# A limit of two weight chunks in flight for the first five loads, and the identity loaded on ScalarE's queue

## The chip, the cores and the metric

The program runs on the 8 cores of one Trainium2 chip. The cores exchange nothing: two cores work on each of the four batch elements, and each writes one half of its result (128 of 256 rows). The metric is the device time of the slowest core in microseconds (us). Lower is better.

## The reference

Six blocks follow one another on x (4 batch elements, 256 tokens, 256 features), each behind a layer norm:

```
x = L0_attn_x
x = x + 0.5 * _L0_ffn_ref(_layernorm(x, axis=-1), L0_ffn_gate_w, L0_ffn_W1, ...)
x = x + _L0_attn_ref(_layernorm(x, axis=-1), L0_attn_w_atten, L0_attn_w_proj)
x = x + 0.5 * _L0_ffn_ref(_layernorm(x, axis=-1), L0_ffn_gate_w, L0_ffn_W1, ...)
x = x + 0.5 * _L1_ffn_ref(_layernorm(x, axis=-1), L1_ffn_W, L1_ffn_gate_w, L1_ffn_A, L1_ffn_B)
x = x + _L1_attn_ref(_layernorm(x, axis=-1), L1_attn_Wq, L1_attn_Wk, L1_attn_Wv, L1_attn_Wo)
x = x + 0.5 * _L1_ffn_ref(_layernorm(x, axis=-1), L1_ffn_W, L1_ffn_gate_w, L1_ffn_A, L1_ffn_B)
```

The change lies in the first block, a mixture of 16 experts with 176 hidden units each and a shared one with 352:

```
weights, indices = _gate(xt, gate_w)
combine = jnp.einsum('tk,tke->te', weights, jax.nn.one_hot(indices, E, dtype=weights.dtype))
h1 = jnp.einsum('td,eid->tei', xt, W1)
h3 = jnp.einsum('td,eid->tei', xt, W3)
g = jax.nn.silu(h1) * h3 * combine[:, :, None]
y = jnp.einsum('tei,edi->td', g, W2)
z = jax.nn.silu(xt @ Ws1.T) * (xt @ Ws3.T) @ Ws2.T
```

`_gate` takes a sigmoid of the scores, keeps 2 of 4 groups of experts and 4 experts within them, and scales their scores to a sum of 1.

## The kernel before

Every core keeps its batch element in SBUF, as two tiles of 128 tokens. All hidden units of the expert block, the shared ones first, are cut into CH = 25 chunks of 128 (SC = 3 shared chunks, w0 to w2, and 22 routed ones). A chunk of weights is 128 x 768 in f32 (384 KB): 256 columns each for W1, W3 and W2. SP loads it into one of STAGES = 10 buffers (`scratch`, line 1320). It is split in two bf16 parts: ScalarE rounds it to `w_hi` (line 1354), GpSimd subtracts this from the f32 values and writes `w_lo` in three instructions, one per 256 columns (line 1340). Chunk 1 alone is split by VectorE (lines 1371 and 1375). The second expert block uses the same parts again and loads nothing.

TensorE multiplies hidden chunks with xT in the products hi x hi, hi x lo and lo x hi (`up`, line 520), and the gated chunk with W2 in the same manner (`down`, line 555). Between them ScalarE takes the silu (line 469), VectorE multiplies (lines 347, 349 and 354), ScalarE rounds the result (line 478) and VectorE takes its low part (line 361). From chunk 3 on a chunk is multiplied by the weights of the routing, `comb`, which VectorE computes in some 20 small operations (lines 393 to 438), with the first gated chunks placed between them by hand.

Every engine runs its instructions in the order written, and so does each DMA queue's issuing engine:

- SP issues both x tiles, the identity (the first 144 columns of `cf`, line 1315), w0, the gate weights, w1 to w9; and each later chunk when the buffer of the chunk ten ahead of it has been split. Then the remaining constants and weights.
- ScalarE loads a table, copies twice the identity to `ident2` (line 452), rounds w0, copies xT to bf16 (line 458), rounds w2 and w3, takes the sigmoid of the scores (line 463), loads the table of silu (line 464), rounds w4, and then alternates silu, rounding of results and rounding of w5 and later chunks.
- VectorE does the layer norm (lines 236 to 250), the copies of xT (334), `w_hi` of chunk 1, xT's low part (339), `w_lo` of chunk 1, and then the routing.
- TensorE runs 11 products of zeros (WARM_START, line 277), the transposes of the normalised x (line 293), `add_x` (2 x times the identity into the output's accumulator, line 506), the products of chunk 0 with the routing's logits (line 515) between them, and then the other chunks in turn.

`moe[0]` is the first expert block, `moe[1]` the second. `ld_w[c]` counts the landings in buffer c, 16 for one load.

Of the kernel before, what the change touches and what calls it, by code (L numbers as in the profile page):

```python
# [27 lines left out]
NT = SEQ // P  # L28
# [6 lines left out]
CH = SC + E * I // P  # L35
CW = 3 * D
STAGES = 10
EARLY = 4
BY_VECTOR = 1
WARM_LN = {1: 6, 2: 11, 3: 10, 4: 10, 5: 4}  # L40
WARM_START = 11
WARM_COPY = 1
WARM_ROPE = 3, 2, 4, 4
WARM_MARK = 2, 4, 6
# [31 lines left out]
FIRST = CF["ones"][0]  # L76
# [45 lines left out]
def build(nc, x_in, gate_in, wall_in, wmisc_in, cf_in, cb_in, out):  # L122
    with ExitStack() as ctx:
# [21 lines left out]
        cf = sb("cf", CF_N)  # L145
# [11 lines left out]
        zeros = AQ[:, 0:P + 512]  # L157
# [40 lines left out]
        ld_x, ld_ident = [sem(f"ld_x{q}") for q in range(NT)], sem("ld_ident")  # L198
        warm_up, vector_split = sem("warm_up"), sem("vector_split")
        ld_w = [sem(f"ld_w{s}") for s in range(STAGES)]  # L200
        w_hi_done, w_lo_done = sem("w_hi_done"), sem("w_lo_done")

        moe = [Sems(ctx, nc, 2 * k, f"moe{k}", MOE_SEMS) for k in range(2)]
# [68 lines left out]
        def keep_warm(products, ps=bank[0], src=w_hi):  # L272

            for _ in range(products):
                nc.tensor.matmul(ps, src[:, 0:P], src[:, P:P + 512], start=True, stop=True)  # L277

        def ln_tensor(pe, S, psT, n=NT):
            warm = WARM_LN.get(S.place, 0)  # L280
            keep_warm(warm)

            for k in range(KT):
                for q in range(n):
                    part = xn[:, q * D + k * P:q * D + (k + 1) * P]
                    if k == 0:
                        pe.wait_ge(S["xn"], q + 1)
                    if S is moe[1]:
                        pe.wait_ge(S["xn"], NT + q + 1)
                        tp = nc.tensor.matmul(tile(psT[k], q, P), part, root_diagonal[q], start=True, stop=True,  # L290
                                              skip_group_check=True)
                    else:
                        tp = nc.tensor.transpose(tile(psT[k], q, P), part, ident)
                tp.then_inc(S["tp"], 1)
            if warm:
                keep_warm(WARM_COPY)

# [148 lines left out]
        def moe_scalar(act, S, split):  # L446
# [17 lines left out]
            nc.scalar.preload_act_table(ACT.Silu)  # L464
            split(range(EARLY, EARLY + 1))

# [30 lines left out]
        def moe_tensor(pe, S):  # L497
            lag = LAG[moe.index(S)]

            def add_x():  # L500

                for q in range(NT):
                    pe.wait_ge(ld_x[q], 16)
                pe.wait_ge(ident2_set, 1)
                for q in range(NT):
                    nc.tensor.matmul(psY[q], ident2, tile(x, q), start=True, stop=False, skip_group_check=True)

            ln_tensor(pe, S, moe_psT)

            def logits():  # L510
                pe.wait_ge(S["xtf"], KT)
                pe.wait_ge(ld_gate, 16)
                for q in range(NT):
                    for k in range(KT):
                        mm = nc.tensor.matmul(tile(psG, q, E), xT(q, k), tile(gate, k, E), start=(k == 0), stop=(k == KT - 1))
                mm.then_inc(S["logits"], 1)

            def product(c, m, k, w, xs, first=False, last=False):
                at = slice(c * CW + m * D + k * P, c * CW + m * D + (k + 1) * P)
                return nc.tensor.matmul((h1(c), h3(c))[m], w[:, at], xs[:, k * SEQ:(k + 1) * SEQ], start=first, stop=last,  # L520
                                        skip_group_check=(c == 0))

            def first_up():

                for k in range(KT):
                    pe.wait_ge(S["xhi"], k + 1)
                    for w, done in ((w_hi, w_hi_done), (w_lo, w_lo_done)):
                        for m in range(2):
                            pe.wait_ge(done, 1 if w is w_hi else m + 1)
                            product(0, m, k, w, xT_hi, first=(m == k == 0 and w is w_hi))  # L530
                logits()
                for k in range(KT):
                    pe.wait_ge(S["xlo"], k + 1)
                    for m in range(2):
                        mm = product(0, m, k, w_hi, xT_lo, last=(k == KT - 1))
                mm.then_inc(S["up"], 1)

            def up(c):
                is_split(pe, c, 2)
                if c >= SLOTS:  # L540
                    pe.wait_ge(S["h_free"], c - SLOTS + 1)
                for m in range(2):
                    for k in range(KT):
                        for w, xs in ((w_hi, xT_hi), (w_hi, xT_lo), (w_lo, xT_hi)):
                            mm = product(c, m, k, w, xs, first=(k == 0 and w is w_hi and xs is xT_hi),
                                         last=(k == KT - 1 and w is w_lo))
                mm.then_inc(S["up"], 1)

            def down(c):
                is_split(pe, c)  # L550
                pe.wait_ge(S["glo"], c + 1)
                at, s = slice(c * CW + 2 * D, (c + 1) * CW), c % G_SLOTS
                for q in range(NT):
                    for n, (g, w) in enumerate(((ghi_s, w_hi), (ghi_s, w_lo), (glo_s, w_hi))):
                        mm = nc.tensor.matmul(psY[q], tile(g[s], q, P), w[:, at],  # L555
                                              start=(S is moe[1] and c == n == 0),
                                              stop=(c == CH - 1 and n == 2), skip_group_check=True)
                    if c == CH - 1:
                        mm.then_inc(S["y"], 1)
                if c < CH - 1:  # L560
                    mm.then_inc(S["down"], 1)

            if S is moe[0]:
                add_x()
            first_up()
            for c in range(CH):
                if c:
                    up(c)
                if S is moe[1] and c == 2:
                    pe.wait_ge(rope["x_new"], NT)  # L570
                if S is moe[0] and SC <= c < 2 * SC:
                    down(c - SC)
                if c == COMB_AT[moe.index(S)]:
                    pe.wait_ge(S["comb"], 1)
                    for q in range(NT):
                        mm = nc.tensor.transpose(tile(psC, q, P), tile(comb, q, P), ident)  # L576
                    mm.then_inc(S["combT"], 1)
                if c >= lag and not (S is moe[0] and c - lag < SC):
                    down(c - lag)
            for c in range(CH - lag, CH):  # L580
                down(c)
# [729 lines left out]
        @block.sync  # L1311
        def _(sp):
            for q in range(NT):
                sp.dma_start(tile(x, q), x_in[q * P:(q + 1) * P, :]).then_inc(ld_x[q], 16)
            sp.dma_start(cf[:, 0:FIRST], cf_in[:, 0:FIRST]).then_inc(ld_ident, 16)
            for c in range(CH):
                if c >= STAGES:

                    is_split(sp, c - STAGES)
                sp.dma_start(w_stage[c % STAGES], wall_in[c]).then_inc(ld_w[c % STAGES], 16)  # L1320
                if c == 0:
                    sp.dma_start(gate[:, :], gate_in).then_inc(ld_gate, 16)
            sp.dma_start(cf[:, FIRST:], cf_in[:, FIRST:]).then_inc(ld_cf, 16)
            sp.dma_start(cb[:, :], cb_in).then_inc(ld_cb, 16)
            sp.dma_start(wm[:, :], wmisc_in).then_inc(ld_wm, 16)
            sp.wait_ge(lora[1]["x_new"], 1)
            sp.dma_start(out, x_own).then_inc(st_out, 16)
            sp.wait_ge(st_out, 16)
# [19 lines left out]
        @block.scalar  # L1348
        def _(act):
            def split(chunks):  # L1350
                for c in chunks:
                    if c < CH and c != BY_VECTOR:
                        act.wait_ge(ld_w[c % STAGES], 16 * (c // STAGES + 1))
                        nc.scalar.activation(w_hi[:, c * CW:(c + 1) * CW], w_stage[c % STAGES], ACT.Copy).then_inc(w_hi_done, 1)  # L1354

            moe_scalar(act, moe[0], split)
            rope_scalar(act, rope)
            moe_scalar(act, moe[1], lambda chunks: None)
            nc.scalar.preload_act_table(ACT.Exp)
            lora_scalar(act, lora[0], NT)  # L1360
            mark_scalar(act, mark)
            take_x(act, lora[1], 1, mark, [(x_own, mark_core.psP[0])])
            lora_scalar(act, lora[1], 1)
# [113 lines left out]
```

## Time and profile before

| | us |
|---|---|
| median of 3 runs | 206.23 |
| lowest, highest of the runs | 205.69, 228.07 |
| profiled execution, its own time | 206.15 |
| its span, slowest core (cores 4 and 6) | 204.3 |
| spans of the other cores | 202.4 to 203.6 |

| engine | busy us | share of the span |
|---|---|---|
| TensorE, matmul | 182.3 | 89% |
| VectorE | 132.9 | 65% |
| ScalarE | 104.4 | 51% |
| GpSimd | 63.4 | 31% |

The span runs from the first to the last instruction of a core; the profiled time has 1.85 us around it. Core 6 is the one that the page shows. The first expert block takes the time up to about 64 us, the second one from about 106 to 157. Weight loads fill the first 40 us and a last large load the time to some 54 us. A row of an engine's timeline gives its start, its duration, the line, the operation, output<-input with shapes, and in brackets the idle time just before it with what ended it.

### The profile page before, as it was taken

The page shows a single profiled execution, that of the slowest core. Times are in us where ns is not written, and L with a number is a line of the kernel's source. Part 1 is how long each engine was busy: PE and PEld are TensorE (multiplying, and loading weights), DVE is VectorE, ACT ScalarE, POOL GpSimd, SP SyncE. Part 2 cuts the span into 40 slices and gives each one's busy share as a digit, 9 for nine tenths or more (in the row PEclk, how much of TensorE's full clock was granted, in tenths as well). Part 3 has the DMA queues.
Part 4 walks back from the last instruction along what each step waited for, and adds up shares of the span by engine and source line. Part 5 has one row for each costly group of instructions (what it writes and reads, how often), then busy time and mean ns, then how long its engine had stood idle before and what let it go on. Part 6 is the DMA issues. An engine that isn't in the chain of part 4 may idle for free.

```text
span 204.3 us, 4248 instructions; the slowest of 8 cores (202.4 to 204.3 us)
## 1 busy us (share of the span) xinstructions
PE 182.3 (89%) x1601; PEld 139.7 (68%) x1601; DVE 132.9 (65%) x374; ACT 104.4 (51%) x245; POOL 63.4 (31%) x97
## 2 busy tenths in 40 slices
PE   7686899999998999898989999999999988898772
PEld 2464778888885455576659888888887746357540
DVE  2658286757658579997266639554656578878652
ACT  2379397776534177996335326233344103669410
POOL 0579999999950114000010000000000104700010
PEclk9999999999999999999799999999999999999997
DMA  5999976799000000000000000000000000000000
GB/s 99 277 290 349 331 245 203 207 287 282 18 0 0 3 0 3 2 3 0 0 3 2 0 3 0 3 0 0 5 0 0 3 0 0 0 0 3 3 0 27
DMA packets 4772, 13.54 MB, mean 66 GB/s; under 512 B 656, under 2 KB 1296, under 8 KB 4624
## 3 DMA queue, kind: packets, MB, share of 16 engines
q1 hardware_dynamic: 4752, 13.27, 21.9%
q8 instruction: 13, 0.21, 0.4%
q14 instruction: 7, 0.06, 0.1%
HBM read 13.14 MB, written 0.13 MB: 65 GB/s over the span
## 4 chain that ended last, share of the span: by engine, by line
PE 61%; DVE 19%; ACT 9%; DMA 4%; issue 3%; SPq 1%; POOL 0%; ACTq 0%; DVEq 0%
PE pp L520 28%; PE pp L555 15%; DMA scratch<-in_wall 4%; ACT scratch L721 3%; PE pp L277 2%; ACT scratch L730 2%; DVE scratch L687 2%; PE pp L842 2%; PE pp L973 2%; DVE nmax L681 1%; DVE xn L252 1%; PE pp L787 1%; DVE stats L236 1%; PE pp L757 1%; PE pp L800 1%
## 5 line engine op out<-in xcount | busy, mean ns | idle before, releaser
L520 PE MATMUL pp<-xT_hi,w_hi 128*128 128x256 bf16 x200 | 53.9, 273 | 1.4 <-DVE w_lo L1375 0.5
L520 PE MATMUL pp<-xT_hi,w_lo 128*128 128x256 bf16 x200 | 54.0, 273 | 0.3 <-POOL w_lo L1340 0.3
L520 PE MATMUL pp<-xT_lo,w_hi 128*128 128x256 bf16 x200 | 53.5, 272 | 0.0
L1340 POOL TENSOR_TENSOR w_lo<-scratch,w_hi 128x256 bf16<-128x256 f32 x72 | 49.7, 727 | 3.2 <-ACT w_hi L1354 3.2
L270 POOL TENSOR_TENSOR lnt<-lnt 128x2 f32<-128x2 f32 (+1 forms) x6 | 4.1, 690 | 116.4 <-DVE lnt L242 116.4
L469 ACT ACTIVATE silu<-pp 128x256 f32<-128x256 f32 x50 | 18.7, 378 | 30.9 <-PE pp L520 30.9
L349 DVE TENSOR_TENSOR QKT<-silu,pp 128x256 f32<-128x256 f32 x44 | 18.4, 419 | 23.0 <-ACT silu L469 22.8
L555 PE MATMUL pp<-w_hi,ghi 128*128 128x256 bf16 x100 | 27.2, 272 | 3.4 <-DVE glo L361 3.4
L555 PE MATMUL pp<-w_hi,glo 128*128 128x256 bf16 x100 | 27.3, 273 | 0.0
L555 PE MATMUL pp<-w_lo,ghi 128*128 128x256 bf16 x100 | 27.2, 272 | 0.0
L478 ACT ACTIVATE ghi<-g 128x256 bf16<-128x256 f32 x50 | 20.6, 411 | 13.0 <-DVE g L354 10.5
L361 DVE TENSOR_TENSOR glo<-g,ghi 128x256 bf16<-128x256 f32 x50 | 24.5, 490 | 0.4
L354 DVE TENSOR_TENSOR g<-QKT,pp 128x256 f32<-128x256 f32 x44 | 18.2, 413 | 8.1 <-PE pp L576 8.1
L520 PEld LDWEIGHTS pp<-xT_hi,w_hi 128*128 128x128 bf16 x200 | 19.4, 98 | 5.0 <-ACT xT_hi L458 0.8
L1354 ACT ACTIVATE w_hi<-scratch 128x768 bf16<-128x768 f32 x24 | 19.9, 835 | 4.6 <-DMA scratch<-in_wall 4.6
L520 PEld LDWEIGHTS pp<-xT_hi,w_lo 128*128 128x128 bf16 x200 | 19.6, 98 | 3.0 <-POOL w_lo L1340 0.8
L520 PEld LDWEIGHTS pp<-xT_lo,w_hi 128*128 128x128 bf16 x200 | 19.5, 99 | 2.2
L721 ACT ACTIVATE scratch<-pp,nmax 128x256 f32<-128x256 f32 (+1 forms) x48 | 17.5, 492 | 3.0 <-DVE nmax L681 3.0
L277 PE MATMUL pp<-w_hi 128*128 128x512 bf16 x71 | 18.1, 379 | 0.0
L681 DVE TENSOR_REDUCE nmax<-pp 128x4 f32<-128x1024 f32 (+1 forms) x12 | 12.4, 1038 | 2.8 <-PE pp L787 2.6
L555 PEld LDWEIGHTS pp<-w_hi,ghi 128*128 128x128 bf16 x100 | 9.8, 98 | 5.6 <-issue 2.7
L800 PE MATMUL pp<-cf,scratch 128*128 128x128 f32 x80 | 12.0, 279 | 1.6 <-DVE scratch L687 1.5
(189 smaller groups left out, 287.8 us busy)
## 6 DMA issues: line engine op xcount, KB each, us to landing
scratch<-in_wall SPq DMA_DIRECT2D x25, 384.0 KB, 7.3
wm<-in_wmisc SPq DMA_DIRECT2D x1, 2312.0 KB, 14.1
cf<-in_const_f SPq DMA_DIRECT2D x1, 353.0 KB, 4.7
x<-in_x SPq DMA_DIRECT2D x2, 128.0 KB, 2.9
cb<-in_const_bf SPq DMA_DIRECT2D x1, 224.0 KB, 5.5
out<-x_own SPq DMA_DIRECT2D x1, 128.0 KB, 2.0
cf<-in_const_f SPq DMA_DIRECT2D x1, 72.0 KB, 3.4
gate<-in_gate SPq DMA_DIRECT2D x1, 16.0 KB, 4.8
```

The costliest lines, as they stand in the source:

```text
L277: nc.tensor.matmul(ps, src[:, 0:P], src[:, P:P + 512], start=True, stop=True)
L349: nc.vector.tensor_tensor(u_s[n % (2 * SLOTS)], silu_s[n % SLOTS], h3(n), ALU.mult).then_inc(S["h_free"], 1)
L354: nc.vector.tensor_tensor(g_s[n % SLOTS], u_s[n % (2 * SLOTS)], psC, ALU.mult).then_inc(S["g"], 1)
L361: nc.vector.tensor_tensor(glo_s[s], g_s[n % SLOTS], ghi_s[s], ALU.subtract).then_inc(S["glo"], 1)
L469: nc.scalar.activation(silu_s[n % SLOTS], h1(n), ACT.Silu).then_inc(S["silu"], 1)
L478: nc.scalar.activation(ghi_s[n % G_SLOTS], g_s[n % SLOTS], ACT.Copy).then_inc(S["ghi"], 1)
L520: return nc.tensor.matmul((h1(c), h3(c))[m], w[:, at], xs[:, k * SEQ:(k + 1) * SEQ], start=first, stop=last, skip_group_check=(c == 0))
L555: mm = nc.tensor.matmul(psY[q], tile(g[s], q, P), w[:, at], start=(S is moe[1] and c == n == 0), stop=(c == CH - 1 and n == 2), skip_group ...
L681: nc.vector.tensor_reduce(m, src.rearrange("p a (c k) -> p a c k", c=2), axis=AX, op=ALU.max, negate=True).then_inc(S["nmax"], 1)
L721: e = nc.scalar.activation(Pr[q][:, (2 * a + c) * nk:(2 * a + c + 1) * nk], psS[q][:, a * 512 + c * nk:a * 512 + (c + 1) * nk], ACT.Exp, b ...
L1340: nc.gpsimd.tensor_tensor(w_lo[:, at], tile(w_stage[c % STAGES], m), w_hi[:, at], ALU.subtract).then_inc(w_lo_done, 1)
L1354: nc.scalar.activation(w_hi[:, c * CW:(c + 1) * CW], w_stage[c % STAGES], ACT.Copy).then_inc(w_hi_done, 1)
```

## The change

- SP no longer loads the identity. ScalarE issues this load as the first instruction of its program.
- Before w1, SP waits until both x tiles have landed. Before each chunk c from 2 to 5 (ALONE = 5) it waits until chunk c - 2 has landed. w6 to w9 are issued without a wait, later chunks as before.
- In the first expert block `add_x` stands ahead of the transposes, and three products of zeros (WARM_WEIGHTS) take its old place ahead of chunk 0's products.

```
+ALONE = 5
+WARM_WEIGHTS = 3
...
+            if S is moe[0]:
+                add_x()
             ln_tensor(pe, S, moe_psT)
...
             if S is moe[0]:
-                add_x()
+                keep_warm(WARM_WEIGHTS, src=zeros)
             first_up()
...
                 sp.dma_start(tile(x, q), x_in[q * P:(q + 1) * P, :]).then_inc(ld_x[q], 16)
-            sp.dma_start(cf[:, 0:FIRST], cf_in[:, 0:FIRST]).then_inc(ld_ident, 16)
             for c in range(CH):
+                if c == 1:
+                    for q in range(NT):
+                        sp.wait_ge(ld_x[q], 16)
+                elif 2 <= c <= ALONE:
+                    sp.wait_ge(ld_w[c - 2], 16)
                 if c >= STAGES:
...
+            nc.scalar.dma_start(cf[:, 0:FIRST], cf_in[:, 0:FIRST]).then_inc(ld_ident, 16)
             moe_scalar(act, moe[0], split)
```

SP's program from the first load on, before; `x`, `cf`, `scratch` and `gate` are the destinations, and the waits are those of the first instruction of a row:

```order
L1314 DMA x<-in_x 128x256 x2
L1315 DMA cf<-in_const_f 128x144
L1320 DMA scratch<-in_wall 128x768
L1322 DMA gate<-in_gate 128x32
L1320 DMA scratch<-in_wall 128x768 x9
L1320 DMA scratch<-in_wall 128x768 [waits w_lo_done]
```

The same place of SP's program in the changed kernel:

```order
L1318 DMA x<-in_x 128x256 x2
L1328 DMA scratch<-in_wall 128x768
L1330 DMA gate<-in_gate 128x32
L1328 DMA scratch<-in_wall 128x768 [waits ld_x1,ld_x0]
L1328 DMA scratch<-in_wall 128x768 [waits ld_w0]
L1328 DMA scratch<-in_wall 128x768 [waits ld_w1]
L1328 DMA scratch<-in_wall 128x768 [waits ld_w2]
L1328 DMA scratch<-in_wall 128x768 [waits ld_w3]
L1328 DMA scratch<-in_wall 128x768 x4
L1328 DMA scratch<-in_wall 128x768 [waits w_lo_done]
```

The load of `cf` is gone from here, w1 to w5 each carry a wait on a landing, and the four loads behind them carry none.

TensorE's program behind the opening products of zeros, before; line 293 are the transposes, line 506 is `add_x`, line 520 the products of chunk 0:

```order
L277 MATMUL pp<-AQ 128x512 x10
L293 MATMUL pp<-cf,xn 128x128 [waits moe0_xn,ld_ident]
L293 MATMUL pp<-cf,xn 128x128 [waits moe0_xn]
L293 MATMUL pp<-cf,xn 128x128 x2
L506 MATMUL pp<-x,ident 128x256 [waits ident2_set,ld_x1,ld_x0]
L506 MATMUL pp<-x,ident 128x256
L520 MATMUL pp<-xT_hi,w_hi 128x256 [waits w_hi_done,moe0_xhi]
```

The same place of TensorE's program in the changed kernel, where `AQ` holds the zeros:

```order
L279 MATMUL pp<-AQ 128x512 x10
L508 MATMUL pp<-x,ident 128x256 [waits ld_x1,ident2_set,ld_x0,ld_ident]
L508 MATMUL pp<-x,ident 128x256
L295 MATMUL pp<-cf,xn 128x128 [waits moe0_xn] x2
L295 MATMUL pp<-cf,xn 128x128 x2
L279 MATMUL pp<-AQ 128x512 x3
L524 MATMUL pp<-xT_hi,w_hi 128x256 [waits w_hi_done,moe0_xhi]
```

`add_x` moved from behind the transposes to ahead of them, and three products of zeros stand between the transposes and chunk 0.

## Rows read from the trace of the kernel before

**Rows 1.** The page: the chain that ended last, by line

```profile
PE pp L520 28%; PE pp L555 15%; DMA scratch<-in_wall 4%; ACT scratch L721 3%; PE pp L277 2%; ACT scratch L730 2%; DVE scratch L687 2%; PE pp L842 2%; PE pp L973 2%; DVE nmax L681 1%; DVE xn L252 1%; PE pp L787 1%; DVE stats L236 1%; PE pp L757 1%; PE pp L800 1%
```

**Rows 2.** That chain in order of time, core 6: start us, us, what

```profile
1.63 0.42 SPq L1315
...
3.99 8.21 DMA scratch<-in_wall
...
12.22 0.84 ACT w_hi L1354
...
14.47 0.84 ACT w_hi L1354
...
15.68 0.42 DVE g L347
...
19.24 0.42 DVE g L347
...
21.25 0.81 PE pp L555 x6
...
27.26 0.82 PE pp L555 x6
```

**Rows 3.** Line 1320, core 6: landing of w0, w3 and w4

```profile
DMA to landing us min/median/max: 5.0/5.0/5.0
...
DMA to landing us min/median/max: 8.2/8.2/8.2
...
DMA to landing us min/median/max: 9.4/9.4/9.4
```

**Rows 4.** Cores: us from first to last instruction, mean granted TensorE clock

```profile
core 0: 202.9 us, clock 0.994
...
core 6: 204.3 us, clock 0.987
```

**Rows 5.** A stretch of core 6: length, engines' busy us, PEclk, DMA, GB/s

```profile
64.50:105.80 41.30, 37.15 (x351) 23.88 (x349) 29.91 (x63) 24.81 (x61) 4.66 (x5) 0.96 0.01 2
```

**Rows 6.** Line 1320, loads issued between 25 and 38 us: cores 1, 4, 6

```profile
DMA to landing us min/median/max: 3.8/4.3/5.3
...
DMA to landing us min/median/max: 3.5/3.9/4.4
...
DMA to landing us min/median/max: 3.3/4.0/4.6
```

**Rows 7.** Timeline of core 6, first 12 us

```profile
1.25 4.03 PE L277 MATMUL pp<-AQ 128*128 128x512 bf16 x11 [1.25 <-DVE AQ L1378]
...
2.10 0.43 SPq L1320 DMA_DIRECT2D scratch<-in_wall  x1
...
5.01 0.31 ACT L452 ACTIVATE ident<-cf 128x128 f32<-128x128 f32 x1 [3.01 <-DMA cf<-in_const_f]
...
6.96 0.78 PE L293 MATMUL pp<-cf,xn 128*128 128x128 f32 x4 [1.68 <-DVE xn L250]
...
7.57 1.03 PE L506 MATMUL pp<-x,ident 128*128 128x256 f32 x4
...
10.86 0.94 DVE L1375 TENSOR_TENSOR w_lo<-scratch,w_hi 128x768 bf16<-128x768 f32 x1
```

**Rows 8.** Line 1314, the two loads of x: cores 1 and 6

```profile
DMA to landing us min/median/max: 2.2/2.9/3.7
...
DMA to landing us min/median/max: 2.3/2.9/3.4
```

**Rows 9.** Timeline of ScalarE, core 6, w5 and the third silu

```profile
16.46 1.56 ACT L1354 ACTIVATE w_hi<-scratch 128x768 bf16<-128x768 f32 x2
17.93 0.36 ACT L469 ACTIVATE silu<-pp 128x256 f32<-128x256 f32 x1
```

**Rows 10.** Timeline of core 6: GpSimd's long stretch; TensorE at the last chunk

```profile
11.76 47.42 POOL L1340 TENSOR_TENSOR w_lo<-scratch,w_hi 128x256 bf16<-128x256 f32 x69 [1.44 <-ACT w_hi L1354]
...
59.35 0.27 PE L520 MATMUL pp<-xT_hi,w_hi 128*128 128x256 bf16 x1
```

## The prediction

> **What bounds the kernel now.** I read the page's chain first. The two matmul lines of the expert blocks alone own 43% of it [rows 1]. From 27.3 us on these run without a gap through the first block, so a change in the first 20 us can only move the point at which that dense stretch begins. The chain in order of time says what sets this point [rows 2]. After the fourth weight chunk (w3; chunks count from w0) is issued at 3.99 us, 8.21 us pass until it has landed at 12.20. ScalarE then rounds it (12.22), takes the routing scores, loads a table, rounds w4 (14.47, 2.25 behind w3) and gives the first silu. VectorE gates the first chunk with it at 15.68 and works through the routing, TensorE goes on at 21.25 and is dense from 27.26. The start is thus w3's landing plus a fixed train of work.
>
> Next I read how long the loads take. w0 needs 5.0 us from issue to landing, w3 8.2, w4 9.4 [rows 3]: each stands behind more loads on one queue. Issued at 2.10, 3.99 and, 0.45 later, 4.45, they land at about 7.1, 12.2 and 13.9: one chunk per 1.7 us.
>
> The profiled execution took 206.15 us; its slowest span is 204.3, so 1.85 lie around it. The median of the runs shown is 206.23, 0.08 above. Core 6 sets the span, core 0 ends 1.4 us sooner [rows 4]. On core 6 the mean granted clock is 0.96 between 64.5 and 105.8 us [rows 5], so part of what parts the cores arises far behind the change; I leave that as it is.
>
> **What two loads in flight cost.** The trace shows this state itself: after 25 us a load is issued every 2 us as a buffer comes free, and with about two in flight one takes 3.3 to 4.6 us on core 6, median 4.0; core 4's median is 3.9, core 1's 4.3 with a longest of 5.3 [rows 6]. I take 4.0 us, core 6's median; the ends are 3.3 (the shortest there) and 5.0 (w0 today). Two loads per 4.0 us are one per 2.0 us, slower than today's 1.7. So the change does not raise the pace: it gives the first chunks a head start, which later chunks use up.
>
> The Trainium skill ("DMA: Bandwidth & Descriptors", section "Anatomy of one DMA — SWDGE (gpsimd) path") puts a DMA at some 2.0 us fixed plus its bytes at 436 GB/s, fitted on another issuing path. For a chunk of 384 KB that would be about 2.9 us, an estimate from that page; no load in rows 6 came below 3.3. By it w3 would land near 9.4 us and the kernel gain some 2 us.
>
> **The sum, on core 6.**
> - *Identity off SP's queue.* Its issue filled 1.63 to 2.05 us [rows 2], w0's 2.10 on [rows 7]; w0 moves up by 0.47, to 1.63. On ScalarE it costs about the same 0.4 us, ahead of that engine's first table load; its next work waited until 5.01 for the identity [rows 7]. Cost 0, hidden by that wait; uncovered it would be 0.4.
> - *w0* lands at 1.63 + 4.0 = 5.6 (today 7.1).
> - *w1* now waits on both x tiles. The second x load is issued at 1.15; loads of x take 2.3 and 3.4 us on core 6, 2.2 and 3.7 on core 1 [rows 8]. I take 2.3, core 6's own shorter one: 3.45, so w1 is issued at 3.5 and lands at 7.5. Behind it on SP stand only loads.
> - *w2* is issued when w0 is in: 5.65, lands 9.65 (today some 10.8: GpSimd takes it up at 11.76 [rows 10], about 0.9 behind the landing, since the rounding between them takes 0.84 [rows 2]). *w3* follows w1: 7.55, lands 11.55 instead of 12.20: **0.65 us sooner**.
> - *w4* follows w2: lands 13.7. ScalarE is ready for it at 14.47 - 0.65 = 13.8. Cost 0, but only 0.1 to spare.
> - *w5* follows w3: lands 15.6; ScalarE took w5 at 16.46 [rows 9], now 15.8. Cost 0. w6 is issued behind it without a wait and lands one chunk later, 1.2 to 1.7 us: 16.8 to 17.3, against a wish at about 16.5. That can hold the silu for the third chunk (17.93 [rows 9]) by 0.3 to 0.8; VectorE uses it at 19.24 in the routing train [rows 2], 1 us after it is ready, which covers this.
> - *add_x ahead of the transposes.* Its 1.03 us stood behind them [rows 7]; now they begin after it. The transposes waited for xn until 6.96 while the opening matmuls end at 5.28, so on core 6 it fits the gap. Where x comes sooner it holds the transposes by up to 0.6 us. The three warming products take at most 3 x 4.03/11 = 1.1 us [rows 7], at least nothing, since PE waits there for w0's rounding. Both delay only the first chunk's products and the logits; the logits ended near 11 us and are read behind w3's rounding, now at 12.4. Cost 0; without that cover up to 1.7.
> - *GpSimd.* It makes the low weight parts from w2 on in one unbroken stretch, 11.76 to 59.18 [rows 10], and TensorE comes to the last chunk at 59.35 [rows 10], needing two of that chunk's three parts, ready 0.7 before 59.18: 0.9 of slack. Its start follows w2: 9.65 + 0.9 = 10.6, or 1.15 sooner, so the end stays clear of TensorE's gain of 0.65.
>
> Sum: 206.15 - 0.65 = **205.5 us**.
>
> **Rivals.**
> 1. *No gain.* The break-even is a load of about 4.25 us: there w3 lands at 3.5 + 2 x 4.25 + 0.1 = 12.1 and w4 at 1.63 + 3 x 4.25 + 0.1 = 14.5, both today's times. Core 1's median is 4.3; or a late second x (4.85 on core 1) shifts w1 and w3 by 1.3. So the limit does not bring the chunks sooner at all: 206.2, within 205.9 and 206.6.
> 2. *The limit is the new wait: slower.* At 4.7 us a load, w3 lands at 13.0 (+0.8) and w4 at 15.8, where ScalarE stands ready at 15.3; the first silu is 1.4 us late and the whole train with it: 207.5. At 5.0 us it is +2.3, 208.4. For it: w0 takes 5.0 today, with 8 cores starting together, and on core 1 a paced load reaches 5.3 [rows 6]. Against it: w0's 5.0 has four others behind it on the queue.
>    The Trainium skill's "Rules for kernel authors" on the same page stands on this side: issue a DMA early and wait on it late, so that its fixed cost overlaps; here SP itself would sit out that cost before it issues the next load. The trace agrees in part: nine loads in flight deliver at one per 1.7 us, two at one per 2.0.
> 3. *Loads are as short as the shortest, 3.3 us.* Then w1 lands at 6.8 and w3 at 10.15, 2.05 sooner; w4 at 11.7 is in time; GpSimd starts 2.5 sooner. VectorE's low part of w1, ending at 11.80 [rows 7], moves up with x and w1 and does not bind. 204.1. For it: core 6's shortest paced load; against it: the medians of all cores shown, 3.9 and more.
>
> **How the numbers follow.** Chances: my forecast (loads 3.7 to 4.15 us) 0.45, no gain 0.25, slower 0.18, the quick case 0.12. The likeliest's own range is 204.9 to 205.9. The range for 8 in 10 takes in all of the middle and most of both ends: 204.2 to 207.4. A measurement of this kernel tells some 2% from no change, 4.1 us. Gaining that needs w3 at 8.1 us, below what two loads of 3.3 give; losing it needs loads of 5.6 us three times running on the slowest core. So 0.02 each, and 0.96 within.
>
> **What would show it.** Loads of line 1328 issued in steps of about 2 us up to w5, each with 3.3 to 5 us to landing; ScalarE's rounding of w3 at about 11.6 and the score near 12.4; GpSimd's long stretch beginning near 10.6; no wait of ScalarE on w4 longer than 0.3; TensorE dense from about 26.6. I am wrong if loads take over 4.25 us, if ScalarE waits on w5 or w6 in place of w3, or if TensorE's clock falls in a longer gap between the first chunks, which would take VectorE's place as what ends last.

## The result and the profile after

| | before | after |
|---|---|---|
| median of the runs, us | 206.69 | 211.48 |
| lowest, us | 205.69 | 209.34 |
| profiled execution, its own time, us | 206.15 | 212.76 |
| its slowest span, us | 204.3 (cores 4, 6) | 210.9 (core 4) |

The time rose: the ratio is 1.0225, with a 95% interval of 1.0174 to 1.0275. All ratios are formed from the executions that count as fast and all medians from every one, and the profiled execution of after, the longest of its four, counts as slow (1.6% above the lowest), so its core 4 shows the strong form of the loss. Spans and granted clocks of the cores after (answers to [rows 4]):

```profile
core 0: 204.2 us, clock 0.986
...
core 3: 206.6 us, clock 0.987
core 4: 210.9 us, clock 0.969
...
core 6: 203.4 us, clock 0.994
core 7: 206.4 us, clock 0.986
```

One core decides the time here. On core 6, where [rows 2] and [rows 7] were read, the span is even 0.9 shorter than before. Which core is the slowest changes: in the four executions of after it is 4, 2, 6 and 7. A change that costs nothing on one core and 6.6 us on another has to be read on the slowest one, and priced for the worst of eight.

The page of after, core 4: busy times, granted clock in 40 slices of 5.3 us, data rate in the same slices, the share of the chain, and two of the costliest groups, GpSimd's low weight parts and ScalarE's rounding of the weights:

```profile
PE 187.0 (89%) x1604; PEld 142.3 (67%) x1604; DVE 134.3 (64%) x374; ACT 104.8 (50%) x245; POOL 63.3 (30%) x97
...
PEclk9999759999999999999799999999999999999997
...
GB/s 112 188 146 279 295 299 250 154 197 399 189 0 0 3 0 0 5 0 3 0 0 5 0 3 0 0 3 0 3 2 0 3 0 0 0 0 3 3 0 26
...
PE 61%; DVE 17%; DMA 9%; ACT 8%; issue 3%; POOL 0%; SPq 0%; ACTq 0%; DVEq 0%
...
L1348 POOL TENSOR_TENSOR w_lo<-scratch,w_hi 128x256 bf16<-128x256 f32 x72 | 49.5, 725 | 10.0 <-ACT w_hi L1362 10.0
...
L1362 ACT ACTIVATE w_hi<-scratch 128x768 bf16<-128x768 f32 x24 | 20.1, 838 | 9.5 <-DMA scratch<-in_wall 9.5
```

Between 5.3 and 15.8 us the queue moves 188 and 146 GB/s; before, core 6's page has 277 and 290 in its second and third slices. ScalarE waits 9.5 us for chunks (4.6 before, core 6), GpSimd 10.0 us for rounded ones (3.2 before, core 6), and the granted clock shows a 7 and a 5 near 21 to 32 us. So there are late weights, a late GpSimd and a slower TensorE; which of them set the time is read below.

The chain of core 4 in order of time (answers to [rows 2]; columns: start us, us, what):

```profile
1.14 2.91 DMA x<-in_x
4.13 4.49 DMA scratch<-in_wall
8.63 4.32 DMA scratch<-in_wall
13.34 7.42 DMA scratch<-in_wall
20.79 0.84 ACT w_hi L1362
...
24.80 1.44 PE pp L559 x6
26.24 2.56 PE pp L524 x12
...
33.59 0.81 PE pp L559 x6
34.40 1.31 PE pp L524 x12
```

The first row is the second x tile, the next three are w1, w3 and w6. w3 is in at 12.95 (forecast 11.55; before, 11.97 on this core and 12.20 on core 6), and then the chain does not leave the queue as it did before: it goes on to w6, which lands at 20.76. TensorE starts again at 24.80 and then needs 2.56 us for twelve products that take 1.31 later on. The same two restarts on core 4 before:

```profile
21.00 0.82 PE pp L555 x6
...
27.01 0.81 PE pp L555 x6
```

The first restart is 3.8 us later (24.80 for 21.00), the second 6.6 later (33.59 for 27.01), which is the whole loss of the span. So on this core the late weights cost 3.8 us, by way of the routing, and the slower products between the two restarts 2.8 more.

From issue to landing on core 4, the loads w0, w3, w4, w5 and w6 (line 1328; answers to [rows 3]):

```profile
DMA to landing us min/median/max: 5.5/5.5/5.5
...
DMA to landing us min/median/max: 4.3/4.3/4.3
...
DMA to landing us min/median/max: 4.0/4.0/4.0
...
DMA to landing us min/median/max: 6.0/6.0/6.0
...
DMA to landing us min/median/max: 7.4/7.4/7.4
```

They were issued at 1.62, 8.63, 10.75, 12.97 and 13.34, so w5 landed at 19.0 and w6 at 20.8; before, core 4 had issued these two at 5.12 and 5.83 and had them at 14.5 and 15.7. The same on all cores: w5 lands at 15.8 to 19.0 (14.5 to 15.3 before) and w6 at 17.7 to 20.8 (15.4 to 16.6). The three cores with the latest w6 (7, 3 and 4: 19.3, 19.8, 20.8) are the three with the longest spans (206.4, 206.6, 210.9).

The late landings on core 4 follow a stretch in which its queue moved hardly anything, though w5 to w9 had been issued at 12.97 to 14.77 (stretches of 1 us; the last two columns are DMA share and GB/s):

```profile
14.00:15.00 1.00, 0.60 (x6) 0.29 (x3) 0.90 (x6) 1.00 (x1) 1.00 (x2) 1.00 0.09 37
15.00:16.00 1.00, 0.74 (x7) 0.68 (x8) 0.23 (x2) 0.99 (x3) 0.83 (x2) 1.00 0.36 40
```

Before, no stretch of 1 us from 6 to 16 us on this core has under 220 GB/s. Core 3 of after has 52 and 22 in the same place, core 0 has 209 and 147. Why the queue stands nearly still there is not shown.

ScalarE on core 4 (answers to [rows 9]; in brackets the idle time before a row): the rounding of w3, w5 and w6, and the third silu; then two rows from further on.

```profile
12.98 0.84 ACT L1362 ACTIVATE w_hi<-scratch 128x768 bf16<-128x768 f32 x1 [1.37 <-DMA scratch<-in_wall]
...
19.01 0.85 ACT L1362 ACTIVATE w_hi<-scratch 128x768 bf16<-128x768 f32 x1 [1.70 <-DMA scratch<-in_wall]
20.79 0.84 ACT L1362 ACTIVATE w_hi<-scratch 128x768 bf16<-128x768 f32 x1 [0.93 <-DMA scratch<-in_wall]
21.54 0.37 ACT L471 ACTIVATE silu<-pp 128x256 f32<-128x256 f32 x1
...
28.84 0.39 ACT L471 ACTIVATE silu<-pp 128x256 f32<-128x256 f32 x1 [3.31 <-PE pp L524]
32.48 0.42 ACT L480 ACTIVATE ghi<-g 128x256 bf16<-128x256 f32 x1 [3.26 <-DVE g L356]
```

The third silu stands behind w5 and w6 in ScalarE's program and runs at 21.54, where core 6 had it at 17.93 before (core 4 at 17.70). VectorE has placed its third gating inside the routing, so `comb` comes at 23.66 on core 4 (20.10 before) and TensorE idles:

```profile
24.80 0.37 PE L559 MATMUL pp<-w_hi,ghi 128*128 128x256 bf16 x1 [4.18 <-DVE glo L363]
```

What the gap does to the clock, on core 4 (columns: stretch, length, busy us and count of PE, PEld, DVE, ACT and POOL, granted clock, DMA share, GB/s):

```profile
13.00:17.00 4.00, 3.08 (x27) 2.27 (x25) 1.75 (x10) 3.69 (x7) 3.40 (x6) 1.00 0.49 153
...
21.00:25.00 4.00, 0.20 (x2) 0.17 (x3) 2.39 (x8) 3.84 (x9) 4.00 (x7) 0.86 1.04 306
25.00:29.00 4.00, 4.00 (x20) 2.76 (x19) 0.46 (x1) 0.69 (x2) 4.00 (x7) 0.50 1.00 299
```

In the row 25 to 29 TensorE is busy throughout but does 20 matmuls at a granted 0.50, the lower level of 1.2 GHz, right behind the stretch in which it did two; before, the same stretch of core 4 has 1.00 throughout and TensorE was busy for all of 21 to 25; its row 25 to 29 was

```profile
25.00:29.00 4.00, 3.60 (x34) 3.02 (x33) 3.05 (x9) 3.20 (x8) 4.00 (x7) 1.00 0.95 291
```

The slow TensorE is what ScalarE waits for at 28.84, and so the rounding of later chunks is late as well. GpSimd, core 4 and then core 6 (answers to [rows 10]):

```profile
33.71 31.69 POOL L1348 TENSOR_TENSOR w_lo<-scratch,w_hi 128x256 bf16<-128x256 f32 x45 [3.94 <-ACT w_hi L1362]
```

```profile
27.76 31.42 POOL L1348 TENSOR_TENSOR w_lo<-scratch,w_hi 128x256 bf16<-128x256 f32 x45 [0.33 <-ACT w_hi L1362]
```

With the same 45 parts still to do, core 4 begins 6 us later than core 6 and ends at 65.40 in place of 59.18. But TensorE does not wait for it. It comes to the last chunk on core 4 at

```profile
65.68 0.27 PE L524 MATMUL pp<-xT_hi,w_hi 128*128 128x256 bf16 x1
```

which is 0.28 behind the end of GpSimd's last part, and was 0.17 behind it on core 6 before [rows 10]; from 20 us to the end of the block none of TensorE's waits on this core is put down to GpSimd. So the loss runs through the routing and TensorE, and GpSimd is late beside them. The first block of core 4 ends at 70.7 (64.1 before): all 6.6 us of the span's loss lie there, and the later blocks take what they took.

### The profile page after: what moved, and what is told of

The parts are those of the page before. It is cut to its first block, busy times and chain, and to the rows that moved or that the text cites. A ratio compares the mean times of both kernels' runs of the same rounds, so it can differ in the third digit from the quotient of the medians.

```text
span 210.9 us, 4255 instructions; the slowest of 8 cores (203.4 to 210.9 us)
## 1 busy us (share of the span) xinstructions
PE 187.0 (89%) x1604; PEld 142.3 (67%) x1604; DVE 134.3 (64%) x374; ACT 104.8 (50%) x245; POOL 63.3 (30%) x97
## 4 chain that ended last, share of the span: by engine, by line
PE 61%; DVE 17%; DMA 9%; ACT 8%; issue 3%; POOL 0%; SPq 0%; ACTq 0%; DVEq 0%
PE pp L524 28%; PE pp L559 15%; DMA scratch<-in_wall 8%; ACT scratch L725 2%; PE pp L279 2%; ACT scratch L734 2%; DVE scratch L691 2%; PE pp L846 2%; PE pp L977 2%; DVE nmax L685 1%; DMA x<-in_x 1%; DVE xn L254 1%; PE pp L791 1%; DVE stats L238 1%; PE pp L761 1%
## 5 line engine op out<-in xcount | busy, mean ns | idle before, releaser
L524 PE MATMUL pp<-xT_hi,w_hi 128*128 128x256 bf16 x200 | 54.7, 277 | 1.7 <-POOL w_lo L1348 0.7
L524 PE MATMUL pp<-xT_hi,w_lo 128*128 128x256 bf16 x200 | 54.8, 276 | 0.4 <-POOL w_lo L1348 0.3
L524 PE MATMUL pp<-xT_lo,w_hi 128*128 128x256 bf16 x200 | 54.2, 276 | 0.0
L471 ACT ACTIVATE silu<-pp 128x256 f32<-128x256 f32 x50 | 18.8, 380 | 32.3 <-PE pp L524 32.3
L559 PE MATMUL pp<-w_hi,ghi 128*128 128x256 bf16 x100 | 27.8, 278 | 6.6 <-DVE glo L363 6.6
L351 DVE TENSOR_TENSOR QKT<-silu,pp 128x256 f32<-128x256 f32 x44 | 18.5, 420 | 22.8 <-ACT silu L471 22.8
L559 PE MATMUL pp<-w_hi,glo 128*128 128x256 bf16 x100 | 27.8, 278 | 0.0
L559 PE MATMUL pp<-w_lo,ghi 128*128 128x256 bf16 x100 | 27.8, 278 | 0.0
L480 ACT ACTIVATE ghi<-g 128x256 bf16<-128x256 f32 x50 | 20.6, 412 | 14.0 <-DVE g L356 11.5
L363 DVE TENSOR_TENSOR glo<-g,ghi 128x256 bf16<-128x256 f32 x50 | 26.2, 524 | 0.4
L524 PEld LDWEIGHTS pp<-xT_hi,w_lo 128*128 128x128 bf16 x200 | 19.8, 99 | 3.5 <-POOL w_lo L1348 0.9
L524 PEld LDWEIGHTS pp<-xT_lo,w_hi 128*128 128x128 bf16 x200 | 19.8, 100 | 2.6
L685 DVE TENSOR_REDUCE nmax<-pp 128x4 f32<-128x1024 f32 (+1 forms) x12 | 12.4, 1041 | 2.8 <-PE pp L791 2.6
```

What stands on the lines that cost most here:

```text
L351: nc.vector.tensor_tensor(u_s[n % (2 * SLOTS)], silu_s[n % SLOTS], h3(n), ALU.mult).then_inc(S["h_free"], 1)
L363: nc.vector.tensor_tensor(glo_s[s], g_s[n % SLOTS], ghi_s[s], ALU.subtract).then_inc(S["glo"], 1)
L471: nc.scalar.activation(silu_s[n % SLOTS], h1(n), ACT.Silu).then_inc(S["silu"], 1)
L480: nc.scalar.activation(ghi_s[n % G_SLOTS], g_s[n % SLOTS], ACT.Copy).then_inc(S["ghi"], 1)
L559: mm = nc.tensor.matmul(psY[q], tile(g[s], q, P), w[:, at], start=(S is moe[1] and c == n == 0), stop=(c == CH - 1 and n == 2), skip_group ...
L685: nc.vector.tensor_reduce(m, src.rearrange("p a (c k) -> p a c k", c=2), axis=AX, op=ALU.max, negate=True).then_inc(S["nmax"], 1)
```

## The experiments

Each ratio is against the kernel before, measured beside the run; its medians were 206.01, 206.13 and 206.16.

| run | what it is | median us | ratio, 95% interval |
|---|---|---|---|
| rest_only | all of the change but SP's waits | 206.15 | 0.9996, 0.9968 to 1.0025 |
| limit_only | SP's waits alone | 211.56 | 1.0257, 1.0181 to 1.0333 |
| alone3 | limit up to w3 | 208.6 | 1.0116, 1.0064 to 1.0168 |
| xwait_only | only the wait on x | 207.52 | 1.0077, 1.0049 to 1.0105 |
| warm_gaps | after, warm products in the gaps | 209.06 | 1.0108, 1.0061 to 1.0156 |
| three | three in flight up to w5 | 207.71 | 1.0085, 1.0052 to 1.0118 |
| early3 | rest_only, EARLY = 3 | 206.5 | 1.0013, 0.9984 to 1.0043 |
| after_early3 | after, EARLY = 3 | 209.25 | 1.0147, 1.0103 to 1.0191 |
| alone9 | limit up to w9 | 210.23 | 1.0228, 1.0182 to 1.0274 |
| no_xwait | after without the wait on x | 210.54 | 1.0230, 1.0187 to 1.0273 |
| rest_warm | rest_only, warm products in the gaps | 206.3 | 1.0006, 0.9982 to 1.0030 |

**Which part costs.** rest_only takes SP's waits out of the changed kernel, as shown; limit_only puts the same lines, with ALONE = 5, into the kernel before and nothing else.

```
-                if c == 1:
-                    for q in range(NT):
-                        sp.wait_ge(ld_x[q], 16)
-                elif 2 <= c <= ALONE:
-                    sp.wait_ge(ld_w[c - 2], 16)
```

> The changed kernel without SP's waits (identity on ScalarE's queue, add_x early, three warming products stay). Theory A, the limit starves the queues (w5 and w6 land 1.4 to 4 us later than before, w7 to w10 after them): the loss goes, 205.5 to 207 us, w6 lands at 15.5 to 16.6 us. Theory B, the new order on TensorE and the identity's queue lose the time (gaps, lower granted clock): 209 us or more, as in the changed kernel.

> The kernel before with SP's waits alone (x tiles before w1, chunk c - 2 before chunks 2 to 5). Theory A: the whole loss, 209 to 212 us, w6 landing at 17.5 us or later. Theory B: about 206 us.

Measured: 0.9996 and 1.0257. In limit_only w6 lands at 16.8 to 20.2 (expected 17.5 or later). The waits carry the whole loss; the identity on ScalarE's queue, `add_x` ahead of the transposes and the three products of zeros cost and give nothing that can be measured. In rest_only w0 is issued at 1.61, 0.5 sooner than before, but lands at 6.6 to 7.8 (6.9 to 7.6 before): the head start on the queue is not kept.

**How far the limit reaches.** alone3 and alone9 change one number of the changed kernel; alone9 also takes away the burst of w6 to w9 behind w5.

```
-ALONE = 5
+ALONE = 3
```

> The changed kernel with ALONE = 3: only w1, w2 and w3 wait, and w4 to w9 are issued right behind w3, from about 8 us on. Theory A (what costs is that w6 is issued only at 12.4 to 13.9 us, after w3 has landed): w6 issued near 9.5 us lands by 15.5 to 17, ScalarE does not wait for it, 206 to 207.5 us. Theory C (the wait on x and the slow first two loads cost the time already): 208.5 us or more.

```
-ALONE = 5
+ALONE = 9
```

> The changed kernel with ALONE = 9: the limit of two in flight holds for all ten buffers. If the delay of w5 to w9 comes from the burst of five loads issued together behind w3 (each shares the queues with the others), w6 now lands by 18.5 us, ScalarE waits less, and the time falls to 208.5 to 210.5. If it comes from the pace of two in flight alone (one chunk per 2 us), w6 is issued at w4's landing near 14.7 and lands at 18 to 19, w9 near 24.5, as late as now or later: 211 to 213.5.

Measured: 1.0116 with the limit up to w3, 1.0225 up to w5, 1.0228 up to w9. In alone3 w6 is issued at 9.2 to 10.5 and yet lands at 17.4 to 19.9, hardly sooner than in after, and the time is 208.6. So Theory A, by which only w6's late issue costs, missed on both counts: the waits ahead of w2 and w3 alone keep w6 late. What alone3 is spared is a longer gap: TensorE's gap that begins at 20 to 22 us is 1.9 on seven cores, as on most cores before, and the granted clock stays at 1.00 from 21 to 29 us there. Only on core 5, the slowest, it is 2.45, followed by 0.67.

In alone9 w5 has one load behind it in place of four and takes 3.1 to 4.0 us, where after has 3.6 to 6.0; so the burst does lengthen w5. But w6 still lands at 17.8 to 18.8, and the shortage moves on: w8 lands at 21.6 to 22.8 and w9 at 23.8 to 26.8 (17.5 to 18.8 and 18.6 to 19.7 before). The median of 210.23 lies in the band expected for the burst, while w9 lands where the pace of two in flight puts it; the ratio shows no gain. Data rates in two stretches of core 4, alone9 first, then the kernel before (same columns as above):

```profile
13.00:17.00 4.00, 2.46 (x21) 1.72 (x19) 2.57 (x13) 3.56 (x6) 3.79 (x7) 1.00 0.79 194
17.00:21.00 4.00, 2.12 (x18) 1.69 (x18) 3.13 (x13) 2.73 (x6) 3.85 (x7) 1.00 0.81 215
```

```profile
13.00:17.00 4.00, 2.90 (x26) 2.14 (x25) 2.57 (x16) 3.71 (x7) 4.00 (x7) 1.00 1.00 320
```

Two in flight move 194 and 215 GB/s here, the deep queue 320. Without the burst the first chunks behind the limit come sooner, the later ones later, and the ratio is the same. The pace of two in flight thus costs the time with the burst and without it.

**The wait on x, and one load more in flight.** Three edits of the changed kernel: xwait_only keeps the wait on x alone, no_xwait all but that, three lets one load more into flight.

```
-ALONE = 5
+ALONE = 1
```

> The changed kernel with ALONE = 1: w1 waits for both x tiles, nothing behind it waits. Theory A: 205.5 to 207 us, since from 4 us on all loads stand in the queue; w3 lands at 11.5 to 12.5. Theory C: 208.5 us or more.

```
-                if c == 1:
-                    for q in range(NT):
-                        sp.wait_ge(ld_x[q], 16)
-                elif 2 <= c <= ALONE:
+                if 2 <= c <= ALONE:
```

> The changed kernel without the wait on x ahead of w1; chunks 2 to 5 keep theirs. w1 is issued at 2.5 instead of 3.6 to 4.3 us. If the start of w1 carries through the pairs (w1, w3, w5), w3 lands 0.5 to 1.5 us sooner than in the changed kernel, w6 is issued 0.5 to 1.5 sooner, and the time is 208.5 to 210.5; w0 may land later, since w1 then shares the queues with it. If the chunk waits alone carry the loss: 211 or more.

```
-                elif 2 <= c <= ALONE:
-                    sp.wait_ge(ld_w[c - 2], 16)
+                elif 3 <= c <= ALONE:
+                    sp.wait_ge(ld_w[c - 3], 16)
```

> The changed kernel with three chunks in flight: chunk c of 3 to 5 waits for chunk c - 3. Theory A: w3 is issued at w0's landing (about 7 us), w5 at w2's (about 10), w6 at about 10.5 and lands near 16, ScalarE waits for it 0.5 at most: 206.5 to 208 us, between the wait on x alone (207.5) and the two in flight (211). If w5 and w6 are late because the queue pair or the memory is slow there and not because they are issued late: 210 or more.

Measured: 1.0077 for the wait on x alone, 1.0085 with three in flight behind it, 1.0230 with two in flight and no wait on x. The wait on x issues w1 at 3.8 to 4.6 in place of 2.6 in rest_only, and costs some 1.5 us where a deep queue follows; 207.52 lies between the bands of both theories. It adds nothing that shows to a limit of two, which costs the same with and without it. Nor does a limit of three show a cost beyond the wait on x, though its w9 lands at 21.0 to 22.6 (19.2 to 21.1 in xwait_only). So the step from three in flight to two is where the time is lost. In no_xwait w3 lands at 11.5 to 12.9 and w6 is issued 0.5 to 0.6 sooner than in after, as expected, without a gain. The chain of its core 0 is that of after:

```profile
2.55 5.96 DMA scratch<-in_wall
8.53 4.01 DMA scratch<-in_wall
13.40 8.48 DMA scratch<-in_wall
21.90 0.84 ACT w_hi L1359
...
24.58 1.44 PE pp L559 x6
26.02 2.56 PE pp L524 x12
```

w1 is issued 1.6 us sooner than in after and still lands at 8.5 (8.6 on core 4 of after). Here the last load on the chain is w7, issued at 13.40 behind w5 and w6. This execution is of ordinary length (210.45, median 210.54), and its clock falls behind the gap as on core 4 of after (columns as above):

```profile
21.00:25.00 4.00, 0.42 (x3) 0.32 (x4) 2.27 (x7) 2.98 (x7) 4.00 (x8) 0.74 1.02 287
25.00:29.00 4.00, 4.00 (x20) 2.76 (x19) 0.87 (x2) 1.23 (x2) 3.91 (x6) 0.50 0.95 320
```

**How much of it is the clock.** In warm_gaps the changed kernel gets four and eight products of zeros behind the `up` of chunks 3 and 4, ahead of the first gated chunks' products, where TensorE idles; rest_warm puts four and five there in rest_only.

```
+WARM_GAPS = {3: 4, 4: 8}
...
+                if S is moe[0] and c in WARM_GAPS:
+                    keep_warm(WARM_GAPS[c], ps=bank[4], src=zeros)
```

> The changed kernel with 4 products of zeros behind the up products of chunk 3 and 8 behind those of chunk 4, into a bank that is free there: TensorE is busy in the gaps in which it waits for VectorE's first two low parts. If a share of the loss is the lower granted clock behind these gaps (0.50 on core 4 between 25 and 29 us), the granted clock stays near 1.00 there and the time falls by 1 to 2 us, to 209 to 210. If the late chunks alone cost the time, 210.5 to 212.

> Without SP's waits, and with 4 and 5 products of zeros behind the up products of chunks 3 and 4. In the kernel before two of eight cores lose their clock between 9 and 21 us (0.50 to 0.94). If that ever sets the slowest core, 205 to 205.8; if GpSimd's unbroken stretch sets the end of the first block on every core, 205.8 to 206.5, no change.

Measured: 1.0108 where after has 1.0225, and 1.0006 without the limit. The stretch behind the gap on core 3, after and then warm_gaps:

```profile
25.00:29.00 4.00, 4.00 (x28) 3.17 (x27) 0.00 (x0) 0.83 (x2) 4.00 (x7) 0.72 1.00 288
```

```profile
25.00:29.00 4.00, 3.85 (x36) 3.47 (x37) 0.82 (x3) 1.23 (x2) 4.00 (x7) 1.00 1.00 327
```

The clock stays at 1.00, and 36 matmuls are done where 28 were. The weights are no sooner in this run (on core 3 w5 is rounded at 18.72, 18.50 in after, and w7 lands at 22.5, 21.0 in after); TensorE starts again 1.5 us later there and has made this up by 31 us, so the two spans are equal. This parts the loss in two: by the ratios about half is the clock that falls behind the longer gap, the rest the late weights. The intervals leave room on either side of a half; core 4 of after has 2.8 of 6.6 us. The kernel without the limit gains nothing from four and five such products: in rest_only the gap near 20 us is 1.9 at most, and the granted clock is 1.00 from 21 to 29 us on all cores.

**Is the point at which routing starts the only one that counts?** EARLY is the first chunk that ScalarE rounds behind the scores of the routing; 3 puts w3 behind them. early3 makes this edit in rest_only, after_early3 in the changed kernel.

```
-EARLY = 4
+EARLY = 3
```

> Without SP's waits, and EARLY = 3: ScalarE rounds w3 behind the scores instead of ahead of them, and each later chunk one step later. The scores then wait for w2 alone: score near 11.1 instead of 12, the first silu near 13.5 instead of 14.4. If the train from the score on sets the start of the dense stretch: 205.2 to 205.8. If GpSimd, which then gets w4 on later, sets the end: 206 to 207.5.

> The changed kernel with EARLY = 3, so that ScalarE meets w5 and w6 one silu later. If ScalarE's waits on w5 and w6 in its program order hold the silus and through them the routing, the routing's end moves up by 1 to 2 us and the time to 209 to 210.5. If GpSimd, whose chunks are as late as before, sets the end, no change: 211 to 212.

Measured: 1.0013 and 1.0147. In early3 the score comes 0.8 us sooner on core 0 than in rest_only (first rows) and GpSimd ends no sooner (second rows). rest_only, core 0:

```profile
11.96 0.18 ACT L465 ACTIVATE score<-pp 128x32 f32<-128x32 f32 x1
...
11.13 47.55 POOL L1343 TENSOR_TENSOR w_lo<-scratch,w_hi 128x256 bf16<-128x256 f32 x69 [1.34 <-ACT w_hi L1357]
```

early3, core 0:

```profile
11.12 0.20 ACT L465 ACTIVATE score<-pp 128x32 f32<-128x32 f32 x1 [0.35 <-PE pp L519]
...
25.93 33.60 POOL L1343 TENSOR_TENSOR w_lo<-scratch,w_hi 128x256 bf16<-128x256 f32 x48 [0.43 <-ACT w_hi L1357]
```

GpSimd ends at 58.7 and 59.5, and the time does not move. So 0.8 us sooner at the start of routing is worth nothing by itself: GpSimd's unbroken stretch stands just behind. From the end of GpSimd's last part to the start of TensorE's last `up` product it is 0.64 us on all eight cores of early3, and TensorE's first product on the last chunk begins right behind the part that it needs (58.96 behind 58.90 on core 0); before, the distance is 0.75 to 1.97, 1.37 on core 6.

after_early3 takes w3 off the path of the scores and lets ScalarE meet w5 and w6 one silu later; 209.25 is what was expected if ScalarE's waits hold the routing. There the same distance is again 0.64, and 1.5 to 2.0 in after: with the routing sooner, GpSimd becomes what TensorE waits for at the end, and in after it is not. Its interval (1.0103 to 1.0191) and that of after (1.0174 to 1.0275) overlap a little, so what it gives back, about a third of the loss, is not certain, and most of the loss stays.

No version was found that beats the kernel before.

## Why the prediction was wrong

The forecast was 205.5 us within 204.2 to 207.4, with 0.96 for no change that can be told; measured were 211.48 and a ratio of 1.0225.

- **The step that failed is w5 and w6**: "*w5* follows w3: lands 15.6 ... Cost 0. w6 is issued behind it without a wait and lands one chunk later, 1.2 to 1.7 us: 16.8 to 17.3 ... which covers this." w5 landed at 15.8 to 19.0 and w6 at 17.7 to 20.8. Two errors are in it. w5 was given the 4.0 us of a load with one other beside it, but it has w6 to w9 issued right behind it within 2 us and took 3.6 to 6.0. And w6 was placed by the pace of an already full queue, though the queue starts from two loads there: issued at 12.4 to 13.9, it took 5.2 to 7.4.
- **The cover named there is 1 us.** On core 6 it held: w6 came 0.47 late for ScalarE, the third silu ran at 18.50, and VectorE took it at 19.73. On core 4 the third silu ran at 21.54, 3.6 behind [rows 9], far beyond that cover.
- **"So the change does not raise the pace: it gives the first chunks a head start, which later chunks use up."** This named the mechanism, but no price was put on what the later chunks lose. The head start did not come on w3, and the later chunks paid: from w3 to w6 three chunks more landed on core 4 within 3.7 us before (12.0 to 15.7) and within 7.8 after (12.95 to 20.76).
- **w0's 4.0 us was mis-sized**: 4.6 to 5.5 on all cores, though nothing stood behind it on SP's queue but the small gate load until 3.6 to 4.3. "Against it: w0's 5.0 has four others behind it" was the wrong reading of [rows 3]; the first load takes some 5 us with or without them (5.0 to 6.2 in rest_only, issued at the same time with loads behind it, 0.4 more on the mean). With this, w2 is issued at 6.3 to 7.1 in place of 5.65.
- **w1 was mis-sized too**, and w3 follows it: x was in only at 3.5 to 4.2, so w1 was issued at 3.6 to 4.3 in place of 3.5, and it took 4.0 to 5.1. So w3 is issued at 7.7 to 8.9 and lands at 12.0 to 13.5 in place of 11.55, where it landed at 11.4 to 12.2 before. The gain of 0.65 was not there.
- **The 4.0 us for w2, w3 and w4 was right**: 3.1 to 4.3, 3.1 to 5.0 and 3.3 to 4.3. The Trainium skill's fit ("DMA: Bandwidth & Descriptors", "Anatomy of one DMA — SWDGE (gpsimd) path"), by which I had estimated 2.9 us, would have been too short for every one of them; the measurement decides. By the steps of the sum, the estimate from that page would have brought w3 2.8 us forward, where the prediction names a gain of some 2.
- **The clock, and ScalarE's wait on w5 or w6, were named as what would make it wrong and had no price.** A gap of 4.18 us on core 4 was followed by 0.50. By warm_gaps this is about half of the loss.
- **GpSimd's slack of 0.9** fits core 6, but not every core: from the end of its last part to TensorE's last `up` product core 7 had 0.75 us before and core 6 1.37, where 0.64 means a wait. As a limit on gains it held (early3). It is not where the loss arose: in after GpSimd waited 10.0 us on core 4, and TensorE still came later than its parts.
- **Rival 2 had the side and not the place.** It put the loss on w4 with a price of 1.4 to 2.3 us over before. On core 4 ScalarE did not wait for w4: it was in at 14.8 and was taken at 15.22. The wait came one and two chunks later. The rule that I set beside it, the Trainium skill's "Rules for kernel authors" ("DMA: Bandwidth & Descriptors": issue early, wait late), would have been the better guide: SP's waits alone gave 1.0257.
- **Cost 0 for the identity, `add_x` and the warming products** holds: rest_only, 0.9996.

What stays open: why the step from three loads in flight to two costs so much more than the step from ten to three. Why w6 is hardly sooner in alone3, though it is issued 3 us sooner. And what holds some cores' queues nearly still behind the issue of w5 to w9, and why on other cores in each execution.

## What to carry to other kernels

A limit on loads in flight is priced by the pace it allows, summed over all chunks up to the point at which the stock ahead is needed, not by the landing of the first chunk that a consumer waits for; each later chunk must be set against the wish of an engine that works in program order. Where a change can lengthen a gap of TensorE, price the gap's own end (the granted clock behind it) with rows from a stretch at either level. And price the loads for the slowest of all cores: the median load of one core hid what w5 and w6 took on the worst, and in the profiled execution the core read before was unharmed.

## What the runs showed of the hardware

- The first weight load of this program takes 4.6 to 5.5 us in after, with only the small gate load issued behind it until 3.6 us at the soonest, and 4.8 to 5.5 in the kernel before with seven or eight behind it before it lands.
- The load w5 takes longer when others are issued right behind it: 3.6 to 6.0 us with w6 to w9 behind it within 2 us, 3.1 to 4.0 with w6 alone (alone9).
- Three loads in flight keep the pace that this kernel needs (1.0085, with 1.0077 for the wait on x alone), two do not (1.0230 without that wait): 194 to 215 GB/s on a core with two (alone9), 320 with the deep queue.
